# One layer of a sequence model on eight cores: the calls of every engine in another order

## The chip, the cores and the metric

The kernel runs on the eight cores of one Trainium2 chip. Each core computes the whole layer for its own 128 of the 1,024 tokens, and no core talks to another. Core n reads the tokens up to its own last one, with zero rows put ahead of them, so that all cores run the same program on 1,024 rows. The metric is the device time of the slowest core in microseconds; a comparison of two kernels is made over several runs of both on one chip.

The engines are named as in the profile: PE is TensorE's matmul (PEld its weight load), DVE is VectorE, ACT is ScalarE, POOL is GpSimd and SP is SyncE, which here issues nearly every DMA.

## What is computed

The reference, cut to what matters:

```
h = x * rsqrt(mean(x*x) + eps) * norm_w                  # 1024 x 512
proj = h @ in_proj_w.T                                   # 8192 gate, 8192 hidden, 1024 B, 1024 C, 128 dt
hBC = silu(causal_conv(proj[hidden, B, C], 4 taps))
dt = softplus(dt + dt_bias); A = -exp(A_log)             # 128 heads of 64 channels, 8 groups, state 128
A_cs = cumsum(A * dt) within a chunk of 128 tokens
Y_diag = ((C @ B.T) * exp(segsum)) @ (hidden * dt)       # within the chunk
Y_off = C @ prev_states * exp(A_cs)                      # from all chunks ahead of it
y = (Y_diag + Y_off + D * hidden) * silu(gate)
y = y * rsqrt(mean over the group(y*y) + eps) * gnorm_w
x1 = layernorm(2 * x + y @ out_proj_w.T)
g, u = silu(x1 @ w_gate.T * s_gate), x1 @ w_up.T * s_up  # integer weights, 1376 wide
out = layernorm(x1 + (g * u) @ w_down.T * s_down)
```

All in float32. A core needs the output of its own 128 tokens alone, but the states of every chunk ahead.

## The kernel before

**Tiles.** The projection is done in 72 tiles of 128 output channels by 1,024 tokens: 8 groups of one B tile and 8 hidden tiles (`N_TILES`, `is_b`). Two tiles make a *duo*; there are 36 (`DUOS`). C, the gates and the output matter for the own chunk alone. "Half" h is half a group's channels, 512 (16 of them), and "pair" p is 256 channels (32).

**High and low parts.** A product of float32 operands is made in three passes, high by high, high by low and low by high. ScalarE makes the high part of an operand by a copy (`split_hi`, `quarters_hi`, `gate_hi`, `split_out_hi`, `hidden_hi`, `cb_high`, `high_part`), GpSimd the low part by a subtraction (`split_lo`, `quarters_lo`, `gate_lo`, `split_out_lo`, `hidden_lo`), VectorE that of a few.

**Duos 0 to 5** (`FAST` = 6) multiply each tile plainly: `project(k, hf)`, 12 matmuls of 512 columns for each half of the tokens. **Duos 6 to 35** do a duo by seven products of 6 such matmuls in place of eight. GpSimd makes four weight combinations (`combine`, three instructions), and some partial results are copied or added within PSUM: `seed_late` (ScalarE, line 854) copies product 1's result for product 3 to add to, `keep_p5` (ScalarE) saves product 2's, `add_fourth` and `add_early` (VectorE, lines 1344 and 1350) make what products 5, 6 and 7 add to. Product 6 ends the duo's first tile, product 7 the second; each counts up `tile_done`.

**A tile's way.** `first_tap(k)` (ScalarE, 909) copies the tile out of PSUM with one tap and the bias; `taps(k)` (VectorE, 1250) adds the three others from PSUM, and with its last one the bank is free; `silu(k)` (ScalarE, 915); `turn(k)` on TensorE, eight transposes, or for a B tile the products with C (16 recorded matmuls); `hidden(m)` (VectorE, from 1322) weights the turned tile and `hidden_hi`, `hidden_lo` split it, or `cb_high`, `cb_low` do for a B tile. A tile may not be turned until the one before has been taken.

**Small jobs.** `prefix(p)`: 21 matmuls of 256 columns, the state's part of a pair, taken by `from_prefix` (VectorE). `within_chunk(h)`, here "diag": the part within the chunk, taken by VectorE's `within_chunk`; it needs `spans(h)` (ScalarE, eight Relus, 959), `decays(h)` (ScalarE, an Exp, 964) and `mixes(h)` (VectorE, 1356). `project_gate(h)`: 24 matmuls of 256 columns, taken by `gate_silu(h)`. `project_c(g)`, taken by `c_first_tap`, `c_taps`, `c_silu`. `turn_y(h)` ("yt") after `gated(h)` (GpSimd), taken by `high_part` and `low_part`. `out_proj(h)`: 12 matmuls, taken by `add_out` and, once in a group, `add_group` (VectorE, 1410) into `acc`, after `square_sum` (ScalarE) and `root` (GpSimd). The small jobs share two PSUM banks in the order of `MISC_JOBS`, so each waits until the job before last has been taken.

**Order.** Each engine runs its own instruction stream in order, and waits are semaphores. The order of the calls comes from `jobs(j, slot)` and `turns(j, slot)` and a few tables of phases: a pattern of nine duos (two groups) that repeats, with four slots in a duo. In the loop TensorE does products 1 and 2, slot A, products 3 and 4, slot B, products 5 and 6, slot C, product 7, slot D; a turn stands in A and in B, a gate, diag or output job in C, a prefix or output job in D. ScalarE, VectorE, GpSimd and SyncE follow loops of their own over the same tables, each with a fixed place for each kind of call. After the loop come `LAST_JOBS`, and the feed-forward part in 11 steps with its weights loaded late.

Of the kernel before, what the change touches and what calls it, by code (L numbers as in the profile page):

```python
# [18 lines left out]
ALU = mybir.AluOpType  # L19
# [6 lines left out]
P = 128  # L26
# [40 lines left out]
SP_STEPS = 8  # L67
# [35 lines left out]
def turns(j, slot):  # L103

    if j == 1:
        return {"C": [0], "D": [1]}.get(slot, [])
    if j > 1 and slot == "A":
        return [2 * j - 2]
    return [2 * j - 1] if j > 1 and slot == ("B" if j >= FAST else "C") else []


def jobs(j, slot):

    i, phase = j // DUO_PERIOD, j % DUO_PERIOD
    h, p, g = 4 * i, 8 * i, 2 * i
    table = {
        0: {"B": [("yt", h - 2)] + [("c", 0)] * (j == 0), "C": [("diag", h - 1)], "D": [("prefix", p - 2)]},
        1: {"C": [("out", h - 2)], "D": [("prefix", p - 1)]},
        2: {"B": [("yt", h - 1)], "C": [("gate", h)], "D": [("prefix", p)]},
        3: {"A": [("out", h - 1)], "C": [("diag", h)], "D": [("prefix", p + 1)]},  # L120
        4: {"A": [("c", g + 1)], "B": [("yt", h)], "C": [("gate", h + 1)], "D": [("prefix", p + 2)]},
        5: {"A": [("out", h)], "C": [("diag", h + 1)], "D": [("prefix", p + 3)]},
        6: {"B": [("yt", h + 1)], "C": [("gate", h + 2)], "D": [("out", h + 1)]},
        7: {"C": [("diag", h + 2)], "D": [("prefix", p + 4)]},
        8: {"A": [("c", g + 2)], "C": [("gate", h + 3)], "D": [("prefix", p + 5)]},
    }
    return [(kind, n) for kind, n in table[phase].get(slot, []) if n >= 0 and (kind != "c" or n < GROUPS)]


def at_phase(j, phase, n, per):  # L130

    m = j // DUO_PERIOD * per + n
    return [m] if j % DUO_PERIOD == phase and 0 <= m else []


def half_of(j, phases):

    return [h for phase, n in phases.items() for h in at_phase(j, phase, n, 4) if h < HALVES]


GATE_SPLITS = {1: 0, 3: 1, 5: 2, 7: 3}
OUT_SPLITS = {2: -1, 4: 0, 8: 2}
OUT_SPLITS_LATE = {5: 1}
FIRST_OUT = 2
SPANS = {2: 0, 4: 1, 6: 2, 8: 3}
DECAYS = {3: 0, 5: 1, 7: 2, 0: -1}
GATED = {0: -2, 2: -1, 4: 0, 6: 1}
ROOTS = {3: -1, 7: 1}
SUMS = {3: -1, 8: 1}


LAST_JOBS = [("turn", N_TILES - 2), ("prefix", PAIRS - 2), ("turn", N_TILES - 1), ("yt", H1), ("diag", H2), ("prefix", PAIRS - 1),
             ("last_yt", 0), ("out", H1), ("last_yt", 1), ("out", H2)]
# [3 lines left out]
MISC_JOBS = [job for j in range(DUOS) for slot in "ABCD" for job in jobs(j, slot)]  # L157
MISC_JOBS += [job for job in LAST_JOBS if job[0] in ("prefix", "yt")]
Y_JOBS = [job for j in range(DUOS) for slot in "CD" for job in jobs(j, slot) if job[0] in ("prefix", "diag")]
Y_JOBS += [("prefix", PAIRS - 2), ("diag", H2), ("prefix", PAIRS - 1)]  # L160


def build(nc, x, valid, norm_w, in_w, params, dt_bias, a_log, d_heads, out_w, w_ffn, s_ffn, s_down, out):
    cs_rows = nc.dram_tensor("cs_rows", (HEADS, P), F32).ap()

    with ExitStack() as ctx:
# [317 lines left out]
        def _(sp):  # L484
# [37 lines left out]
            def load_behind(j, slot):  # L522

                for kind, n in jobs(j, slot):
                    if kind == "gate" and n + 1 < HALVES:
                        load_gate(n + 1)
                    elif kind == "out" and n + 1 < H1:
                        load_out(n + 1)
                    elif kind == "diag" and n + 2 < HALVES:
                        load_cs(n + 2)  # L530
                    elif kind == "c" and n + 1 < GROUPS:
                        load_c(n + 1)

# [20 lines left out]
            load_behind(0, "B")  # L554
# [7 lines left out]
            for j in range(1, DUOS):  # L562
                load_behind(j, "A")
                load_behind(j, "B")
                if 2 * j + 4 < N_TILES:
                    load_tile(2 * j + 4)
                load_behind(j, "C")
                if 2 * j + 5 < N_TILES:
                    load_tile(2 * j + 5)
                load_behind(j, "D")  # L570
                if j >= DUOS - 2:
                    load_out(j - DUOS + HALVES)

            sp.dma_start(s_cols[:, :], s_ffn).then_inc(scales_loaded, 16)
# [14 lines left out]
        def _(pool):  # L589
# [56 lines left out]
            def quarters_lo(j):  # L646

                pool.wait_ge(comb_ready, j - FAST + 1)
                pool.wait_ge(whi_ready, 2 * j + 1)
                nc.gpsimd.tensor_tensor(w_lo[:, j % 2, 0:768], w_raw[:, j % 2, 0:768], w_hi[:, j % 2, 0:768].bitcast(F32),  # L650
                                        ALU.subtract).then_inc(wlo_ready, 1)
                pool.wait_ge(whi_ready, 2 * j + 2)
                nc.gpsimd.tensor_tensor(s_lo[:, j % 2, :], s_raw[:, j % 2, :], w_hi[:, j % 2, 768:].bitcast(F32),  # L653
                                        ALU.subtract).then_inc(wlo_ready, 1)
# [8 lines left out]
            def first_token_sums():  # L663
                pool.wait_ge(hlo_ready, 2 * K_TILES)
                pool.wait_ge(sp_dve, SP_STEPS)
                token_sum(0, t_f[:, 0, :, :], h_hi[:, low, early].bitcast(F32), h_hi[:, low, later].bitcast(F32), ALU.subtract)
                token_sum(1, t_f[:, 1, :, :], h_lo[:, low, early].bitcast(F32), h_lo[:, low, later].bitcast(F32), ALU.subtract)

            def second_token_sum():
                pool.wait_ge(weight_ready, 1)  # L670
                token_sum(2, t_f[:, 0, :, :], t_f[:, 0, :, :], t_f[:, 1, :, :], ALU.add)

            def third_token_sums():
                token_sum(3, t_f[:, 1, :, :], h_hi[:, high, early].bitcast(F32), t_f[:, 0, :, :], ALU.add)
                token_sum(4, t_f[:, 1, :, :], t_f[:, 1, :, :], h_lo[:, high, early].bitcast(F32), ALU.add)

            def more_token_sums():
                token_sum(5, t_f[:, 2, :, :], h_hi[:, low, later].bitcast(F32), t_f[:, 1, :, :], ALU.add)
                token_sum(6, t_f[:, 2, :, :], t_f[:, 2, :, :], h_lo[:, low, later].bitcast(F32), ALU.add)

            def fourth_token_sum():
                token_sum(7, t4_f, h_hi[:, high, later].bitcast(F32), t_f[:, 1, :, :], ALU.subtract)
                token_sum(8, t4_f, t4_f, h_lo[:, high, later].bitcast(F32), ALU.add)
# [24 lines left out]
            def gated(h):  # L708
                pool.wait_ge(diag_ready, h + 1)
                pool.wait_ge(off_ready, 2 * h + 2)  # L710
# [24 lines left out]
            def gate_splits(j):  # L735
# [1200 lines left out]
```

## Time and profile before

| | us |
|---|---|
| median of 3 runs | 757.39 |
| lowest and highest | 756.07, 768.73 |
| span of the profiled execution | 755.3 |
| TensorE busy in it | 716.1 |
| GpSimd, VectorE, ScalarE busy | 591.8, 566.2, 558.1 |

Busy time of an engine is the time in which at least one of its instructions was recorded as under way, so a matmul whose tail runs on while the sequencer waits is counted as busy. The profile also tells the share of its full clock that TensorE was granted, and for idle time which instruction of which engine ended it.

### The profile page before, as it was taken

The numbers are of one execution on the slowest core, as the hardware profiler recorded it, in microseconds if no ns is written. First come the engines' busy times: TensorE is split into PE (matmuls) and PEld (weight loads), VectorE is DVE, ScalarE is ACT, GpSimd is POOL, SyncE is SP. The second block draws the span as 40 slices with busy tenths as digits, with TensorE's granted clock in tenths as the row PEclk, the third lists the DMA queues.
The fourth block names the chain that finished last, engine by engine and source line by source line (L and its number), as shares of the span: only waits on it lengthen the run. The fifth ranks groups of instructions, "written<-read, shape, count | busy, mean of one in ns | idle before, by whom it ended". The sixth has DMA issues, their size and how long they took to land.

```text
span 755.3 us, 11961 instructions; the slowest of 8 cores (751.9 to 755.5 us)
## 1 busy us (share of the span) xinstructions
PE 716.1 (95%) x4168; PEld 612.1 (81%) x4168; DVE 566.2 (75%) x900; ACT 558.1 (74%) x887; POOL 591.8 (78%) x416
## 2 busy tenths in 40 slices
PE   7999998999999989999999999999999999998996
PEld 6777886888888878888888788888888788877884
DVE  3696674778887887888977877888887877887743
ACT  5855968688777777888778688787868688878440
POOL 3369999969978979979978979979969889874500
PEclk8999999999999999999999999999999999999899
DMA  6421313242222423242322324243122323214920
GB/s 196 145 99 31 108 54 107 68 140 70 84 70 88 139 69 126 67 147 75 109 80 98 112 66 132 68 141 99 57 84 85 113 85 111 84 57 86 340 106 14
DMA packets 36571, 75.67 MB, mean 100 GB/s; under 512 B 4512, under 2 KB 5024, under 8 KB 36512
## 3 DMA queue, kind: packets, MB, share of 16 engines
q1 hardware_dynamic: 36512, 74.92, 31.4%
q8 instruction: 33, 0.54, 0.3%
q14 instruction: 26, 0.21, 0.1%
HBM read 74.57 MB, written 0.33 MB: 99 GB/s over the span
## 4 chain that ended last, share of the span: by engine, by line
DVE 31%; PE 28%; ACT 18%; issue 15%; POOL 6%; DMA 1%; ACTq 0%; DVEq 0%; POOLq 0%
DVE conv L1250 23%; PE proj L1610 12%; ACT conv L909 4%; PE proj L1564 4%; ACT decay L959 3%; PE misc L1564 3%; DVE hs_f L1322 2%; PE turn L1721 2%; PE turn L1723 2%; ACT w_hi L833 2%; ACT wo_hi L1023 1%; ACT y_hi L986 1%; PE misc L1744 1%; POOL t_lo L659 1%; DVE y L1370 1%
## 5 line engine op out<-in xcount | busy, mean ns | idle before, releaser
L1250 DVE SCALAR_TENSOR_TENSOR conv<-proj,par,conv 128x1023 f32<-128x1023 f32 (+2 forms) x216 | 275.1, 1280 | 58.8 <-ACT conv L909 53.6
L696 POOL TENSOR_TENSOR hs_lo<-hs_f,hs_hi 128x896 fp32r<-128x896 f32 x63 | 135.1, 2144 | 16.8 <-ACT hs_hi L944 16.8
L909 ACT ACTIVATE conv<-proj,par 128x1024 f32<-128x1024 f32 x72 | 86.5, 1202 | 31.5 <-PE proj L1610 30.2
L1610 PE MATMUL proj<-h_hi,w_hi 128*128 128x512 f32 x240 | 97.1, 404 | 8.6 <-DVE conv L1250 8.5
L915 ACT ACTIVATE conv<-conv 128x1024 f32<-128x1024 f32 x72 | 76.4, 1061 | 29.0 <-DVE conv L1250 28.8
L1610 PE MATMUL proj<-h_lo,w_hi 128*128 128x512 f32 x240 | 94.8, 395 | 0.0
L1322 DVE TENSOR_TENSOR hs_f<-turn,weight 128x512 f32<-128x512 f32 (+1 forms) x128 | 73.5, 616 | 15.0 <-PE turn L1723 15.0
L650 POOL TENSOR_TENSOR w_lo<-w_raw,w_hi 128x768 fp32r<-128x768 f32 x30 | 59.3, 1977 | 32.2 <-ACT w_hi L831 32.2
L706 POOL TENSOR_TENSOR g_lo<-g_raw,g_hi 128x512 fp32r<-128x512 f32 x64 | 82.2, 1318 | 0.0
L1610 PE MATMUL proj<-t_hi,w_hi 128*128 128x512 f32 x180 | 76.1, 423 | 5.8 <-ACT proj L854 5.8
L653 POOL TENSOR_TENSOR s_lo<-s_raw,w_hi 128x1024 fp32r<-128x1024 f32 x30 | 72.2, 2407 | 0.0
L1610 PE MATMUL proj<-t_hi,s_lo 128*128 128x512 f32 x180 | 71.2, 395 | 0.0
L1610 PE MATMUL proj<-h_hi,w_lo 128*128 128x512 f32 x180 | 71.1, 395 | 0.0
L1610 PE MATMUL proj<-t_lo,w_hi 128*128 128x512 f32 x180 | 71.1, 395 | 0.0
L724 POOL TENSOR_TENSOR wo_lo<-wo_raw,wo_hi 128x512 fp32r<-128x512 f32 x56 | 70.8, 1300 | 0.0
L944 ACT ACTIVATE hs_hi<-hs_f 128x896 fp32r<-128x896 f32 x64 | 60.6, 947 | 12.0 <-DVE hid_dt L1328 10.4
L1723 PEld LDWEIGHTS turn<-ident,conv 128*128 128x128 f32 x512 | 59.6, 141 | 11.5 <-ACT conv L915 3.2
L1723 PE MATMUL turn<-ident,conv 128*128 128x128 f32 x512 | 66.4, 273 | 2.3 <-ACT conv L915 2.3
L854 ACT ACTIVATE proj<-proj 128x512 f32<-128x512 f32 x30 | 17.5, 582 | 63.0 <-DVE conv L1250 63.0
L1564 PE MATMUL misc<-hs_hi,cb_hi 128*128 128x256 f32 x224 | 63.3, 283 | 0.0
L1564 PE MATMUL misc<-hs_lo,cb_hi 128*128 128x256 f32 x224 | 63.0, 281 | 0.0
L1564 PE MATMUL misc<-hs_hi,cb_lo 128*128 128x256 f32 x224 | 63.0, 281 | 0.0
(226 smaller groups left out, 1886.4 us busy)
## 6 DMA issues: line engine op xcount, KB each, us to landing
w_raw<-in_w SPq DMA_DIRECT2D x72, 256.0 KB, 3.0
g_raw<-in_w SPq DMA_DIRECT2D x64, 256.0 KB, 4.1
wo_raw<-out_w SPq DMA_DIRECT2D x56, 256.0 KB, 4.1
f_raw<-w_ffn SPq DMA_DIRECT2D x11, 768.0 KB, 15.1
decay<-cs_rows SPq DMA_DIRECT2D x16, 512.0 KB, 3.9
xs<-x SPq DMA_DIRECT2D x4, 512.0 KB, 8.0
w_c<-in_w SPq DMA_DIRECT2D x8, 256.0 KB, 2.7
s_raw<-out_w SPq DMA_DIRECT2D x4, 256.0 KB, 3.5
```

The source lines that it names most:

```text
L653: nc.gpsimd.tensor_tensor(s_lo[:, j % 2, :], s_raw[:, j % 2, :], w_hi[:, j % 2, 768:].bitcast(F32), ALU.subtract).then_inc(wlo_ready, 1)
L696: nc.gpsimd.tensor_tensor(hs_lo[:, p % 2, :, part], hs_f[:, p % 2, :, part], hs_hi[:, p % 2, :, part].bitcast(F32), ALU.subtract).then_inc ...
L706: nc.gpsimd.tensor_tensor(flat(g_lo[:, q, :, :]), flat(g_raw[:, q, :, :]), flat(g_hi[:, q, :, :]).bitcast(F32), ALU.subtract).then_inc(glo ...
L724: nc.gpsimd.tensor_tensor(lo, out_raw(t)[0], hi.bitcast(F32), ALU.subtract).then_inc(wolo_ready, 1)
L909: nc.scalar.activation(conv[:, k % CONV_SLOTS, :], proj[bank_of(k)][:, :], ACT.Identity, scale=tap_col(g, ct, TAPS - 1), bias=bias_col(g, ...
L915: nc.scalar.activation(ct, ct, ACT.Silu).then_inc(silu_ready, 1)
L944: nc.scalar.activation(hs_hi[:, p % 2, :, part], hs_f[:, p % 2, :, part], ACT.Copy).then_inc(hshi_ready, 1)
L1250: nc.vector.scalar_tensor_tensor(dst[:, back:], src[:, 0:TOKENS - back], tap_col(g, ct, TAPS - 1 - back), dst[:, back:], ALU.mult, ALU.add)\
L1322: nc.vector.tensor_tensor(per_head(hs_f[:, p % 2, c0:c1, m % 2 * P:m % 2 * P + P], True), src, wt, ALU.mult)
L1564: ins = nc.tensor.matmul(out_ap, lhs[a](i), rhs[b](i), start=j == 0, stop=j == len(products) - 1)
L1610: ins = nc.tensor.matmul(dst, (quarter_hi, quarter_lo)[a](j, n, i), tokens[b](i), start=start and i + a + b == 0, stop=i + a == 2, skip_gr ...
L1723: ins = nc.tensor.transpose(dst, chunk, ident[:, :])
```

## The change

The tables `turns`, `jobs`, `half_of`, the phase tables and `LAST_JOBS` go, and with them the loops over duos on all five engines. The calls of each engine stand one after the other, with their numbers. `MISC_JOBS` and `Y_JOBS` are lists. The helpers compute what they did; four are cut so that parts can be placed alone: `quarters_hi` and `quarters_lo` into `_a` (the 768 columns of the weights as loaded) and `_b` (the 1,024 of the combinations), the products by twos into seven, the token sums into nine. Some helpers wait for their semaphores in another order. The work, the buffers and the number of instructions are the same.

What moves, by engine:

- TensorE: 18 of the 30 duos of the loop keep their order. In duo 8 `project_c` stands ahead of the turn. In duos 14, 23 and 32 diag stands behind product 7. In 13, 14, 22, 23, 30, 31, 32 the second turn stands between products 3 and 4; in 7, 11, 20 and 29 behind product 5, and `turn_y` of 11, 13, 20, 22, 29 and 31 beside product 5. In 20 and 29 the first turn stands between products 1 and 2. Before the loop some turns, `project_gate(0)` and `(1)` and `within_chunk(1)` change places with a half projection. At the end `within_chunk(15)` stands before `turn_y(14)` and `out_proj(14)` before both last turns.
- ScalarE: `quarters_hi_a` is issued early, in many duos right behind `silu` and in eight of them (of the duo after next) ahead of `seed_late`; `quarters_hi_b` often behind the first `first_tap`; `spans` behind it in duo 11; gates and outputs are split one by one between other calls. `gate_silu` and `square_sum` move by one or two places.
- VectorE: the order of hidden, prefix, add_out, mixes, add_group and add_early changes within a duo; in duo 34 `within_chunk` stands behind both taps.
- GpSimd: the low parts are spread; `root` comes up to a duo earlier.
- SyncE: tables and gates are loaded up to three or four tiles earlier or later.

Duos 8 to 12 of ScalarE, VectorE and TensorE from the diff, and the start and end where they matter ("+" lines alone; the "-" lines are the loops that the listing above shows):

```diff
+            silu(0)
+            c_first_tap(0)
+            first_tap(1)
+            gate_hi(0)
+            split_hi(4)
+            silu(1)
+            first_tap(2)
+            gate_hi(1)
+            c_silu(0)
+            tables()
+            cb_high(0)
+            gate_hi(2)
+            silu(2)
+            split_hi(5)
+            first_tap(3)
+            hidden_hi(0)
+            split_hi(6)
+            gate_hi(3)
...
+            square_sum(0)
+            hidden_hi(6)
+            first_tap(9)
+            spans(1)
+            gate_silu(1)
+            silu(9)
+            decays(1)
...
+            seed_late(8)
+            c_first_tap(2)
+            silu(15)
+            split_out_hi(10)
+            keep_p5(8)
+            hidden_hi(12)
+            quarters_hi_a(9)
+            split_out_hi(11)
+            spans(3)
+            first_tap(16)
+            quarters_hi_b(9)
+            hidden_hi(13)
+            first_tap(17)
+            c_silu(2)
+            silu(16)
+
+            seed_late(9)
+            keep_p5(9)
+            gate_silu(3)
+            silu(17)
+            quarters_hi_a(10)
+            decays(3)
+            hidden_hi(14)
+            high_part(2)
+            hidden_hi(15)
+            first_tap(18)
+            gate_hi(16)
+            quarters_hi_b(10)
+            gate_hi(17)
+            first_tap(19)
+            square_sum(2)
+            silu(18)
+            quarters_hi_a(11)
+
+            seed_late(10)
...
+            high_part(3)
+            quarters_hi_a(12)
+            quarters_hi_b(12)
+            first_tap(22)
+            square_sum(3)
+            spans(4)
+            hidden_hi(18)
+            first_tap(23)
...
+            spans(15)
+            decays(15)
+            hidden_hi(60)
+            first_tap(70)
+            hidden_hi(61)
+            gate_silu(15)
+            first_tap(71)
+            silu(70)
```

VectorE in duo 12, and before it:

```diff
-                add_fourth(j)
-                for h in half_of(j, DECAYS):
-                    mixes(h)
-                behind(j, "A")
-                tile_features(2 * j - 1)
-                add_early(j)
-                behind(j, "B")
-                if j == DUOS - 1:
-                    mixes(H2)
-                else:
-                    for h in half_of(j, SUMS):
-                        add_group(h // 2)
-                taps(2 * j)
...
+            add_fourth(12)
+            add_out(3)
+            mixes(4)
+            hidden(20)
+            add_group(1)
+            add_early(12)
+            taps(24)
+            within_chunk(4)
+            taps(25)
```

TensorE ahead of the loop, in duo 14 and at the end:

```diff
+            project(9, 1)
+            project_gate(1)
+            prefix(2)
+            project(10, 0)
+            turn(8)
+            out_proj(0)
...
+            product_1(14)
+            product_2(14)
+            turn(26)
+            out_proj(4)
+            product_3(14)
+            turn(27)
+            product_4(14)
+            product_5(14)
+            product_6(14)
+            product_7(14)
+            within_chunk(5)
+            prefix(11)
...
+            turn(71)
+            within_chunk(15)
+            turn_y(14)
+            prefix(31)
+            out_proj(14)
+            turn_last_y(0)
+            turn_last_y(1)
+            out_proj(15)
```

## Rows read from the trace of the kernel before

**Rows 1.** The page's first line.

```profile
span 755.3 us, 11961 instructions; the slowest of 8 cores (751.9 to 755.5 us)
```

**Rows 2.** Busy time by stretch: PE, PEld, DVE, ACT, POOL, then clock, DMA share, GB/s.

```profile
130.00:690.00 560.00, 544.87 (x3203) 468.80 (x3202) 449.66 (x702) 439.80 (x685) 483.45 (x330) 1.00 0.29 93
```

**Rows 3.** TensorE's waits from 40 to 130 us: total, times, longest.

```profile
PE misc L1773 <- ACT gate L977: 3.3, 1, 3.3
PE proj L1564 <- DVE conv L1250: 2.3, 2, 1.9
```

**Rows 4.** TensorE's waits from 130 to 690 us.

```profile
PE proj L1610 <- DVE conv L1250: 8.4, 9, 1.8
PE proj L1610 <- ACT proj L854: 6.6, 17, 1.1
```

**Rows 5.** Timeline of TensorE, duos 13 and 14: start, us, instruction, idle before it.

```profile
281.09 0.28 PE L1564 MATMUL misc<-g_hi,h_hi 128*128 128x256 f32 x1
...
283.92 0.39 PE L1610 MATMUL proj<-h_hi,w_hi 128*128 128x512 f32 x1
...
288.37 0.47 PE L1610 MATMUL proj<-h_hi,w_hi 128*128 128x512 f32 x1 [0.50 <-DVE conv L1250]
...
291.25 1.03 PE L1723 MATMUL turn<-ident,conv 128*128 128x128 f32 x8
```

**Rows 6.** The chain that ended last, 88 to 100 us: start, us, what.

```profile
90.41 1.73 PE misc L1744 x16
...
95.00 2.39 PE misc L1564 x21
```

**Rows 7.** Busy time by stretch, columns as in rows 2.

```profile
61.00:71.00 10.00, 8.14 (x34) 6.30 (x33) 6.09 (x8) 5.83 (x7) 9.92 (x6) 0.83 0.08 26
119.00:129.00 10.00, 6.72 (x27) 5.20 (x26) 5.87 (x12) 6.92 (x9) 9.56 (x7) 0.83 0.01 2
```

**Rows 8.** Timeline of ScalarE in duo 8.

```profile
186.22 2.44 ACT L959 ACTIVATE decay<-decay,cs 128x128 f32<-128x128 f32 x8
...
190.45 1.19 ACT L909 ACTIVATE conv<-proj,par 128x1024 f32<-128x1024 f32 x1
```

**Rows 9.** Groups by line, form apart: count, busy us, mean ns, idle before them.

```profile
L1250 DVE SCALAR_TENSOR_TENSOR conv<-proj,par,conv 128x1023 f32<-128x1023 f32 x72 | 92.1, 1279 | 54.8 <-ACT conv L909 54.7
...
L854 ACT ACTIVATE proj<-proj 128x512 f32<-128x512 f32 x30 | 17.5, 582 | 63.8 <-DVE conv L1250 63.8
```

**Rows 10.** Timeline of ScalarE ahead of tile 3's first tap.

```profile
55.67 2.19 ACT L971 ACTIVATE g_hi<-g_raw 128x512 fp32r<-128x512 f32 x4
...
60.66 0.94 ACT L944 ACTIVATE hs_hi<-hs_f 128x896 fp32r<-128x896 f32 x1
61.50 1.19 ACT L909 ACTIVATE conv<-proj,par 128x1024 f32<-128x1024 f32 x1
```

**Rows 11.** Timeline of ScalarE ahead of the silu of gate 1.

```profile
114.73 2.44 ACT L959 ACTIVATE decay<-decay,cs 128x128 f32<-128x128 f32 x8
...
123.21 0.58 ACT L977 ACTIVATE gate<-misc 128x512 f32<-128x512 f32 x1
```

**Rows 12.** Timeline of TensorE: the start of product 3 in duo 9.

```profile
200.14 0.50 PE L1610 MATMUL proj<-t_hi,w_hi 128*128 128x512 f32 x1 [0.49 <-ACT proj L854]
```

**Rows 13.** Timeline of ScalarE ahead of the silu of tile 70.

```profile
690.64 1.28 ACT L915 ACT_TABLE_LOAD   x1
```

**Rows 14.** VectorE and GpSimd at 263 us; durations (min/median/max) of mixes and accumulations.

```profile
262.17 2.38 POOL L653 TENSOR_TENSOR s_lo<-s_raw,w_hi 128x1024 fp32r<-128x1024 f32 x1
...
263.08 2.01 DVE L1410 SCALAR_TENSOR_TENSOR acc<-out_half,cols,acc 128x512 f32<-128x512 f32 x1
...
L1356 DVE SCALAR_TENSOR_TENSOR decay<-decay,cb x16: 1224/1708/2533, 88.0 to 685.5; 128x1024 f32<-128x1024 f32 x16
...
L1410 DVE SCALAR_TENSOR_TENSOR acc<-out_half,cols,acc x7: 742/747/2012, 189.4 to 709.8; 128x512 f32<-128x512 f32 x7
```

**Rows 15.** From issue to landing of the projection's weight loads.

```profile
DMA to landing us min/median/max: 2.4/3.0/12.0
```

More of the change, by code:

```diff
@@ L100 @@
 H1, H2 = HALVES - 2, HALVES - 1
[L103 to L127, printed above, removed]
@@ new lines, in _ @@
+            silu(11)
+            quarters_hi_a(7)
+            keep_p5(6)
+            spans(2)
+            high_part(1)
+            hidden_hi(8)
+            quarters_hi_b(7)
+            first_tap(12)
+            gate_silu(2)
+            hidden_hi(9)
+            first_tap(13)
+            square_sum(1)
+            gate_hi(12)
+            silu(12)
+            seed_late(7)
+            silu(13)
+            keep_p5(7)
+            gate_hi(13)
+            decays(2)
+            hidden_hi(10)
@@ new lines, in _ @@
+            low_part(1)
+            taps(12)
+            taps(13)
+            hidden(10)
+            add_fourth(7)
+            add_out(1)
+            mixes(2)
+            hidden(11)
+            add_early(7)
+            taps(14)
+            within_chunk(2)
+            taps(15)
+            hidden(12)
+            from_prefix(4)
+            add_fourth(8)
+            c_taps(2)
+            add_group(0)
+            add_early(8)
+            hidden(13)
+            taps(16)
+            taps(17)
@@ new lines, in _ @@
+            low_part(5)
+            taps(30)
+            taps(31)
+            hidden(26)
+            add_out(5)
+            add_fourth(16)
+            mixes(6)
+            hidden(27)
+            add_early(16)
+            taps(32)
+            within_chunk(6)
+            taps(33)
+            hidden(28)
+            from_prefix(12)
+            add_fourth(17)
+            add_group(2)
+            c_taps(4)
+            add_early(17)
+            hidden(29)
+            taps(34)
+            taps(35)
@@ new lines, in _ @@
+            add_out(6)
+            add_early(20)
+            low_part(7)
+            hidden(34)
+            taps(40)
+            taps(41)
+            from_prefix(16)
+            hidden(35)
+            add_fourth(21)
+            add_out(7)
+            mixes(8)
+            hidden(36)
+            add_group(3)
+            add_early(21)
+            taps(42)
+            within_chunk(8)
+            taps(43)
+            hidden(37)
+            from_prefix(17)
+            add_fourth(22)
@@ new lines, in _ @@
+            low_part(9)
+            taps(48)
+            taps(49)
+            hidden(42)
+            add_fourth(25)
+            mixes(10)
+            hidden(43)
+            add_out(9)
+            add_early(25)
+            taps(50)
+            within_chunk(10)
+            taps(51)
+            hidden(44)
+            from_prefix(20)
+            add_fourth(26)
+            c_taps(6)
+            add_group(4)
+            add_early(26)
+            hidden(45)
+            taps(52)
+            taps(53)
@@ new lines, in _ @@
+            add_out(10)
+            hidden(50)
+            low_part(11)
+            add_early(29)
+            taps(58)
+            taps(59)
+            from_prefix(24)
+            hidden(51)
+            add_out(11)
+            add_fourth(30)
+            mixes(12)
+            hidden(52)
+            add_early(30)
+            add_group(5)
+            taps(60)
+            within_chunk(12)
+            taps(61)
+            hidden(53)
+            from_prefix(25)
+            add_fourth(31)
```

1910 lines of the change are left out of this document (1537 added, 373 removed).

## The prediction

> **What bounds the kernel now.** I read the page first: the profiled execution spans 755.3 us [rows 1]. Then the busy time by stretch [rows 2]: from 130 to 690 us, where pairs of tiles ("duos" 6 to 35) run one like the other, TensorE is busy 544.9 of 560 us at full clock, and no other engine is over 483.5. TensorE sets the pace; what a new order can give back is its idle time and what follows from it. So I took TensorE's waits next. Before the loop there are two that matter, 3.3 us for a gate's silu and 2.3 us for the taps [rows 3]. In the loop there are nine waits for the taps (8.4 us) and seventeen for the copy `seed_late` (6.6 us) [rows 4]. Of those 15.0 us the reader is to see two things. They are small and many. And a wait costs more than its idle time, as a matmul's tail runs under it: in duo 13 the last product starts at 283.92 [rows 5], its 6 matmuls take 1.40, the prefix job behind takes 2.39 [rows 6], so the next duo should start at 287.71; it starts at 288.37 with 0.50 us of idle time shown [rows 5]. The loss is 0.66 us. A third thing is the clock: in 61 to 71 and in 119 to 129 us the granted share is 0.83 [rows 7], full speed for two thirds and the 1.2 GHz level for 3.4 us of each, right after the two waits of [rows 3]. Work done in 3.4 us at half speed would have taken 1.7, so each costs about 1.7 us more.
>
> **The loop's two rings.** From one duo to the next, product 6 ends a tile: ScalarE's first tap (1.19 [rows 8]), VectorE's three taps (1.28 each [rows 9]), and the next duo's product 1 may start. Product 7 ends the second tile; its taps queue behind the first tile's, then `seed_late` (0.58 [rows 9]) lets product 3 start. Ring A, product 6 to the next product 1, takes 1.2 + 3.9 = 5.1 us with its handovers 5.3. TensorE has a job, product 7 and a job between: with a gate 2.83 [rows 5] + 1.40 + 2.39 = 6.6, with a diagonal 1.7 [rows 6] + 1.40 + 2.39 = 5.5. Ring B, product 6 to the next product 3, takes 1.2 + 7.8 + 0.6 and handovers, 9.8 us; TensorE has the same plus products 1 and 2 (2.9) and a turn (0.8; 1.03 with its tail) [rows 5]: 10.3 with a gate, 9.2 with a diagonal, 0.8 more where another small job stands in. So ring B is short by about 0.6 in duos with a diagonal and no second job, whatever the order; the other waits come from what ScalarE or VectorE does ahead of a tap. That is what the change moves. The part that stays is priced at nothing gained.
>
> **The change, part by part.**
> (a) *Gate highs spread at the start.* `first_tap(3)` starts at 61.50, behind four gate copies in a row (2.19 us from 55.67) and a hidden copy [rows 10]. In the new order two of the copies are issued earlier, one and the hidden copy (0.94, 0.84 net of overlap) behind it: 3 x 0.52 + 0.84 = 2.4 us earlier, against a wait of 1.9 us idle, about 2.1 in starts. The wait goes, and its clock loss with it: 2.1 + 1.6 = 3.7 us. `project_gate(0)` now stands ahead of `turn(3)` on TensorE and one hidden low stands ahead of its last low part on GpSimd; I take no wait for it. Were it to wait, its price is one such instruction, some 2 us.
> (b) *`gate_silu(1)` ahead of `silu(9)`.* `out_proj(0)` needs the bank that this silu frees; it runs at 123.21, since ScalarE did the span table (2.44 us), then the first tap, and waited for its taps [rows 11]. TensorE had come to `out_proj(0)` 3.3 us before [rows 3], at about 120.5, and the gate product ends a prefix job, half a projection and a turn (2.4 + 2.8 + 0.8 us) ahead of that, at about 114.5. The new order puts the tap ahead of the table and the silu right behind it: 114.7 + 1.1 + 2.4 = 118.2, in time. 3.5 us of wait and 1.7 of clock: 5.2 us.
> (c) *Ring A.* Six waits of about 0.5 idle, 0.66 in starts. In 13, 22, 31 the weights' first high part (0.8 us) is done earlier and one copy of the output weights leaves the place ahead of the first tap; that is more than 0.66, which goes whole. In duo 11 a span table of 2.44 us stood before the tap and now stands behind it: 0.66 too. In 20 and 29 the table stays ahead of the tap, one output copy fills an idle gap and the hidden copy comes a little sooner; I take 0.4 of the 0.66. That makes 4 x 0.66 + 2 x 0.4 = 3.4 us. In duos 12, 21, 30 the wait is 1.8 idle (1.9 late) and comes from VectorE, where mix, add_out, hidden, add_early and add_group stand ahead of the taps. The same work stays ahead of them, only add_out fills the 0.6 us in which VectorE waited for the mix, and in duo 30 stands a duo earlier: 3 x 0.6 = 1.8. In 12 and 21 add_early, on which product 7 waits, now stands behind add_group; product 7 will wait about a microsecond there, and product 1 less by as much. Sum 5.2.
> (d) *Ring B.* Duos 8, 17, 26: the first tap starts at 190.45, some 1.8 us after the span table's end [rows 8], with both weight copies between; the next product 3 waits 0.49 idle [rows 12], 0.74 in starts. With the copies taken out of the way ring B fits in 10.3: 3 x 0.74 = 2.2. Duos 15, 24, 33, where a hidden copy moves behind the tap: 3 x 0.46 = 1.4. Duo 6 (diagonal job behind the projection): 1.0. Duo 34, where the diagonal's addition no longer stands between the two taps: 0.8. Sum 5.4. The 0.74 in duos 14, 23, 32 stays.
> (e) Duos 16, 25, 34, short by 0.46 for what ScalarE does ahead of the first tap: in 16 and 25 the same set of calls stays there, nothing gained; in 34 one gate copy of 0.5 us goes behind: 0.2.
> (f) *The end.* `gate_silu(15)` goes ahead of `silu(70)`, and a table load of 1.28 us [rows 13] leaves the chain to `turn(70)`; the gate silu itself (0.58) goes in. But a diagonal job now stands before `turn_y(14)`, and the first last turn behind `out_proj(14)`, which brings the last high parts later by about a microsecond. I take 1.0 gained out of the bounds -1 and +4.
> (g) *What the new order itself makes late.* Every VectorE, ScalarE and GpSimd queue is reordered in 30 duos, and I can't find each meeting. The nearest rows are the waits of [rows 4], 26 in 30 duos: nothing at the low end, as much again as (c) to (e), 10.8, at the other. I take 3.0, one wait of the common size (0.66) every seven duos or so, because the jobs on TensorE keep their order in 18 of 30 duos and I found no ring short there.
> SyncE's loads keep their set; tables and gates move by three or four tiles, and land a duo before use. The wait order inside a helper changes nothing that a row shows: nothing, hidden as all waits must end anyway.
>
> Sum: 3.7 + 5.2 + 5.2 + 5.4 + 0.2 + 1.0 - 3.0 = 17.7 us. 755.3 - 17.7 = 737.6 for the profiled execution. The median of the runs is 757.4, 2.1 above the span: forecast 739.7 us.
>
> Beside (c): VectorE's addition into the accumulator, 0.74 at its quickest, took 2.01 when GpSimd's 2.38 us subtraction had begun before it [rows 14], and the mix lies between 1.22 and 2.53 us. The Trainium skill, SBUF - State Buffer, section "SBUF: two separate sides", says that the two engines share a port pair which one holds for a whole instruction, so that a VectorE instruction with two SBUF inputs stands still while GpSimd's runs; the trace agrees. By that rule (c) is no fixed 1.8 but depends on which GpSimd instruction runs at the time. Beside (f): the Trainium skill, ScalarE: Activation LUTs, section "What ACT_TABLE_LOAD costs", puts a change of set at some 2.66 us with a drain, where the row has 1.28; by the page (f) would be an estimated 1.4 us more and the time 738.3. I use the row.
>
> **The rivals.**
> R1, *the rings give nothing back.* A wait taken from ring A comes again at ring B, which has the same taps behind it, so of (c) to (e) only duo 6 stays. For it: 17 of the 26 waits are ring B's [rows 4], and the diagonal duos are short anyway. Against it: a gate duo has 0.5 us to spare. 755.3 - 3.7 - 5.2 - 1.0 = 745.4, median 747.5.
> R2, *VectorE and GpSimd meet more often.* The 16 mixes go from 1.7, their median, to 2.5 us, and the four or more accumulations at 0.75 to 2.0 [rows 14]: 16 x 0.8 + 4 x 1.3 = 18.0 us, all in front of taps. For it: adjacent quarters are pulled apart and hidden lows put between. Against it: only 3 of 9 duos have VectorE as the limit. 737.6 + 18.0 = 755.6, median 757.7. The page named above is its rule.
> R3, *slower: the weights' high part waits for its DMA ahead of `seed_late`.* In eight duos `quarters_hi_a` of the duo after next stands before `seed_late`, and its load is issued only when product 7 has ended. From there to product 3 TensorE has 2.39 + 2.9 + 0.8 = 6.1 us; less the copies (0.75 and 0.58) the load must land within 4.7 us. The median landing is 3.0, the largest 12.0 [rows 15]. Each microsecond beyond costs up to 8. From 4.7 + 17.7 / 8 = 6.9 us on it eats the whole gain; at 8 us it is 3.3 x 8 = 26 us, and the median 766. For it: gate loads and span tables are in the same queues. Against it: 6.9 us in each of eight duos is more than twice the median of all 72 landings.
>
> **How the numbers follow.** Forecast case 0.60, R1 0.24, R2 0.08, R3 0.08. A measurement tells 2% from no change, so the bounds are 742.2 and 772.5. The forecast case reaches from 732 (nothing in (g), 4 more at the end) to 745; 0.47 of its 0.60 lies below 742.2, and a half failed R1 adds 0.03: faster 0.50. R3 with landings over 9 us: slower 0.03. Same 0.47. The range runs from 731 to 753, which takes in the forecast case and R1 and half of what lies between R1 and R2.
>
> **What would show it.** (a), (b): the two waits of [rows 3] and the dips of [rows 7] gone, and the first duo of the loop about 10 us earlier. (c): waits for taps three and not nine, each about 1 us. (d): seed waits about ten, those behind gate duos gone. (g): waits on lines that had none, above all on product 7 or 5. R1: as many seed waits, longer ones. R2: a mean mix over 2 us. R3: ScalarE's weight copy ended by a DMA. The forecast is wrong if the loop from duo 6 to 35 shortens by less than 6 us or the end grows by more than 3.

## The result, and the profile after

The new kernel took 745.55 us in the median of 5 runs (742.26 to 746.25), 0.983 of the kernel before (95% interval 0.980 to 0.986), so 1.7% faster. Forecast were 739.7 us, 2.3% faster. The profiled execution spans 740.5 us, where 737.6 was forecast for it. In some executions, of the kernel before as of later ones, some cores had a mean granted clock well under 0.98 and took longer; the ratio leaves those executions out, and the experiments below are read on the other cores, which are named.

The first view, span and clock of each core, tells most of the result.

```profile
core 0: 729.5 us, clock 0.991
core 1: 739.9 us, clock 0.987
core 2: 729.4 us, clock 0.996
core 3: 732.1 us, clock 0.991
core 4: 732.1 us, clock 0.995
core 5: 731.7 us, clock 0.994
core 6: 729.9 us, clock 0.996
core 7: 740.5 us, clock 0.987
```

Before, all cores ended within 3.6 us [rows 1]. Now six end at 729 to 732 us, well under the forecast, and two at 740, and the metric is the slowest core. In the five runs of the new kernel 8 of 40 cores took 739.9 us or more, one or two in each run. Only the first of these runs has a trace; what its two slow cores lose can be seen in TensorE's timeline on core 7 (core 1 shows the same wait of 9.97 us):

```profile
92.56 3.65 PE L2826 MATMUL misc<-hid_dt,decay 128*128 128x64 f32 x16 [9.97 <-DVE decay L2155]
```

and in its busy time by stretch, columns as in [rows 2]:

```profile
80.00:90.00 10.00, 2.59 (x16) 1.99 (x14) 10.00 (x1) 4.16 (x7) 10.00 (x8) 0.81 0.00 0
90.00:100.00 10.00, 7.44 (x26) 6.65 (x27) 8.40 (x12) 0.00 (x0) 1.33 (x2) 0.51 0.23 76
```

TensorE waits 10.0 us at the first diagonal job for the first mix (`mixes(0)`, VectorE), and in these 20 us the mean granted clock is 0.66, so it is at its lower level, half speed, for 20 x 0.34 x 2 = 13.6 us, some 7 of them with work. On core 2 there is no such wait and the clock stays at 1.00. The same mix, first on core 7, then on core 2:

```profile
79.65 12.76 DVE L2155 SCALAR_TENSOR_TENSOR decay<-decay,cb 128x1024 f32<-128x1024 f32 x1 [2.88 <-ACT decay L1302]
```

```profile
79.65 2.15 DVE L2155 SCALAR_TENSOR_TENSOR decay<-decay,cb 128x1024 f32<-128x1024 f32 x1 [2.86 <-ACT decay L1302]
```

And GpSimd beside it, core 7 and then core 2:

```profile
76.93 3.79 POOL L808 TENSOR_TENSOR wo_lo<-wo_raw,wo_hi 128x512 fp32r<-128x512 f32 x3
80.68 1.29 POOL L695 TENSOR_TENSOR w_lo<-w_raw,w_hi 128x512 fp32r<-128x512 f32 x1
81.93 2.08 POOL L780 TENSOR_TENSOR hs_lo<-hs_f,hs_hi 128x896 fp32r<-128x896 f32 x1
83.97 1.26 POOL L695 TENSOR_TENSOR w_lo<-w_raw,w_hi 128x512 fp32r<-128x512 f32 x1
85.19 1.26 POOL L808 TENSOR_TENSOR wo_lo<-wo_raw,wo_hi 128x512 fp32r<-128x512 f32 x1
86.41 4.92 POOL L790 TENSOR_TENSOR g_lo<-g_raw,g_hi 128x512 fp32r<-128x512 f32 x4
```

```profile
76.92 3.80 POOL L808 TENSOR_TENSOR wo_lo<-wo_raw,wo_hi 128x512 fp32r<-128x512 f32 x3
80.67 2.27 POOL L695 TENSOR_TENSOR w_lo<-w_raw,w_hi 128x512 fp32r<-128x512 f32 x1
```

On both cores the mix begins while GpSimd's third output low (`split_out_lo(2)`) runs. On core 2 it gets its turn at 80.67, and it is GpSimd's next instruction that stands still (2.27 in place of 1.29). On core 7 GpSimd goes on, eight more instructions without a gap, until it needs a hidden high that itself hangs on VectorE; its row ends at 91.33, and the mix 1.08 later.

Apart from that, the waits of TensorE in the loop, core 7, 130 to 680 us (total, times, longest), against 15.0 us for taps and `seed_late` before [rows 4]. They come to 2.9 us: none is for the taps, where three were forecast, and three are for the seed, where about ten were:

```profile
PE turn L2805 <- ACT conv L1253: 0.6, 1, 0.6
PE proj L2685 <- ACT proj L1192: 0.6, 3, 0.2
PE proj L2685 <- POOL s_lo L736: 0.6, 3, 0.3
PE misc L2855 <- POOL wo_lo L808: 0.6, 1, 0.6
PE misc L2826 <- issue: 0.3, 1, 0.3
PE proj L2685 <- DVE proj L2149: 0.2, 1, 0.2
```

The balance by stage, from the starts of TensorE's jobs in the timeline (the loop runs from product 1 of duo 6 to product 1 of duo 35; for the new kernel's core 7 these rows):

```profile
143.37 0.47 PE L2685 MATMUL proj<-h_hi,w_hi 128*128 128x512 f32 x1
...
660.24 0.47 PE L2685 MATMUL proj<-h_hi,w_hi 128*128 128x512 f32 x1
```

| us | before, core 3 | new, core 7 | new, core 2 | forecast change |
|---|---|---|---|---|
| to projection of tile 1 | 31.5 | 28.5 | 28.5 | 0 |
| from there to the loop | 111.3 | 114.9 | 101.5 | -8.9 |
| loop, duos 6 to 34 | 530.7 | 516.9 | 518.8 | -7.8 |
| duo 35 and the end | 82.1 | 80.3 | 80.6 | -1.0 |
| span | 755.5 | 740.5 | 729.4 | -17.7 |

The first line is no effect of the order: it was 27.9 us on core 5 of the kernel before. The start gave what was forecast (-9.8 on core 2), then 13.4 us were lost on core 7. The loop gave 13.8 us on core 7 in place of 7.8, and between 10.5 and 14.1 over the eight cores.

### The profile page after: what moved, and what is told of

It reads as the page before. It is cut to its first block, busy times and chain, and to the rows that moved or that the text cites. A ratio compares the mean times of both kernels' runs of the same rounds, so it can differ in the third digit from the quotient of the medians.

```text
span 740.5 us, 11961 instructions; the slowest of 8 cores (729.4 to 740.5 us)
## 1 busy us (share of the span) xinstructions
PE 711.5 (96%) x4168; PEld 609.0 (82%) x4168; DVE 574.5 (78%) x900; ACT 557.9 (75%) x887; POOL 594.5 (80%) x416
## 4 chain that ended last, share of the span: by engine, by line
PE 57%; DVE 14%; issue 9%; ACT 9%; POOL 7%; DMA 3%; SPq 1%; POOLq 0%; DVEq 0%; ACTq 0%
PE proj L2685 29%; PE misc L2639 10%; DVE conv L2049 10%; PE turn L2805 5%; PE proj L2639 4%; DMA w_raw<-in_w 3%; ACT conv L1247 2%; POOL wo_lo L808 2%; PE misc L2826 2%; DVE decay L2155 2%; PE turn L2803 1%; PE misc L2855 1%; POOL s_lo L736 1%; PE misc L2857 1%; PE misc L2856 1%
## 5 line engine op out<-in xcount | busy, mean ns | idle before, releaser
L780 POOL TENSOR_TENSOR hs_lo<-hs_f,hs_hi 128x896 fp32r<-128x896 f32 x63 | 139.7, 2221 | 32.8 <-ACT hs_hi L1282 32.7
L790 POOL TENSOR_TENSOR g_lo<-g_raw,g_hi 128x512 fp32r<-128x512 f32 x64 | 84.3, 1341 | 0.0
L732 POOL TENSOR_TENSOR w_lo<-w_raw,w_hi 128x768 fp32r<-128x768 f32 x30 | 57.4, 1912 | 1.5 <-POOL s_raw L727 0.4
L2685 PEld LDWEIGHTS proj<-h_hi,w_hi 128*128 128x128 f32 x240 | 45.1, 188 | 10.8 <-issue 1.4
```

The costliest lines, as they stand in the source:

```text
L780: nc.gpsimd.tensor_tensor(hs_lo[:, p % 2, :, part], hs_f[:, p % 2, :, part], hs_hi[:, p % 2, :, part].bitcast(F32), ALU.subtract).then_inc ...
L790: nc.gpsimd.tensor_tensor(flat(g_lo[:, q, :, :]), flat(g_raw[:, q, :, :]), flat(g_hi[:, q, :, :]).bitcast(F32), ALU.subtract).then_inc(glo ...
L2685: ins = nc.tensor.matmul(dst, (quarter_hi, quarter_lo)[a](j, n, i), tokens[b](i), start=start and i + a + b == 0, stop=i + a == 2, skip_gr ...
```

## The experiments

"e1" and so on are the new kernel with the edits that are named; e2 and e3 stand on the new kernel itself, all from e4 on include e1's wait. The loop's length is always product 1 of duo 6 to product 1 of duo 35. The whole times of the single runs are 746.50 us (e2), 748.20 (e3), 756.22 (e5), 752.56 (e6), 736.10 (e9) and 736.79 (e10); of several runs, lowest to highest, 748.23 to 756.30 (e7), 745.62 to 747.18 (e8), 762.74 to 792.60 (e11), 747.60 to 785.70 (e13) and 761.43 to 761.70 (e14). In e4 to e8, e11, e13 and e14 most of them hold cores at a lower granted clock, so for these the lengths of stretches on undisturbed cores are compared and not the whole times.

**e1, a gap in GpSimd's row.** One wait more, before the low part of tile 8:

```diff
             def split_lo(n):
                 pool.wait_ge(whi_ready, n + 1)
+                if n == 8:
+                    pool.wait_ge(mix_ready, 1)
```

> The new kernel with one wait added: GpSimd waits for the first mix (VectorE, about 80 us) before the low part of tile 8. Theory: on two of eight cores the first mix lost the port to a GpSimd row without a gap and took 12.8 us in place of 2.1; TensorE then waited 10.0 us and ran about 3.5 us longer at half clock. With the wait the row has a gap: the mix takes at most 2.3 us on all eight cores, all cores end between 729 and 733 us, the time is 734 to 736. Rival (a fixed stall of VectorE, code or memory, that has nothing to do with GpSimd): a core or two still with a mix of 12.8 us, and the time stays at 742 to 746.

736.67 us in the median of 4 runs (736.44 to 739.18), 0.9735 of the kernel before (0.9707 to 0.9763). The mix took 2.14 to 2.17 us on all eight cores, which end between 727.3 and 735.0 us, and in the other three runs no core took over 737.4. The one wait gives 8.9 us or 1.2% back. It makes GpSimd stand from the end of its third output low until the mix is done.

**e2 and e3, the row shorter and longer.**

```diff
 e2          split_out_lo(3)
-            for t in range(4, 8):
-                gate_lo(t)
             hidden_lo(4)
+            for t in range(4, 8):
+                gate_lo(t)
 e3          split_lo(9)
+            token_sums(7)
             split_out_lo(3)
             gate_lo(4)
             gate_lo(5)
+            token_sums(8)
```

> The new kernel with the four gate lows (4 to 7) behind hidden low 4 and not ahead of it, so GpSimd's row without a gap ends about 4.9 us earlier (86.4 and not 91.3 us). Theory of the row: where the first mix loses, it takes 7.9 us and TensorE waits 5.1. Rival, a stall of fixed length: 12.8 us again, a wait of 10.0. On cores where it wins: 2.1 us as before.

> The new kernel with token sums 7 and 8 (2.4 us each) moved forward into GpSimd's row, which then ends about 4.7 us later. Theory of the row: where the first mix loses, it takes 17.5 us and TensorE waits 14.7. Rival, a stall of fixed length: 12.8 and 10.0 us again.

One core lost in each: core 5 in e2, core 1 in e3. Their mixes:

```profile
81.44 7.88 DVE L2164 SCALAR_TENSOR_TENSOR decay<-decay,cb 128x1024 f32<-128x1024 f32 x1 [2.86 <-ACT decay L1311]
```

```profile
79.58 17.32 DVE L2164 SCALAR_TENSOR_TENSOR decay<-decay,cb 128x1024 f32<-128x1024 f32 x1 [2.87 <-ACT decay L1311]
```

7.9 and 17.5 us were expected, 7.88 and 17.32 measured, and TensorE waited 5.1 and 14.5. The stall lasts as long as GpSimd's row, so it is no stall of a fixed length. Over the new kernel, e2 and e3 the mix began 1.02 to 1.11 us ahead of the end of GpSimd's third output low on all 24 cores, and 4 of them lost; the losers (1.04 to 1.09) lie among the others. In the kernel before it began 0.60 to 0.63 us ahead of such an end, and none of the eight lost.

**e4, the loop's order of before.** With e1's wait, the new start and the new end.

> The wait of e1, the new start and the new end, but in the loop (duos 6 to 34) the calls of TensorE, ScalarE, VectorE and GpSimd in the order of the kernel before. From product 1 of duo 6 to product 1 of duo 35 the kernel before took 530.7 us, the new one 516.8 and 518.9 on two cores. Theory: the gain there is the order's, so this takes 529 to 532, and the kernel is 11 to 13 us slower than e1. Rival (R1 of the prediction, the rings give nothing back, and the gain came with the earlier start): it takes 520 or less.

769.24 us in the median of 4 runs (768.25 to 781.74), which is no fair comparison. One wait is of the splice: `turn_y(1)` for `gated(1)`, 6.1 us in duo 6 on all eight cores, and 7 to 11 us behind it the six cores 2 to 7 fell to a granted clock of 0.81 for 163 us. Cores 0 and 1 did not. That the wait caused this phase is not shown: in e11 and e14 cores 2 and 3 alone had it, behind a wait of 3.1 us that the others had too. On cores 0 and 1 duos 8 to 34 took 495.3 us, as in the kernel before (496.0) and not as in e1 (481.8 to 486.9), and each duo has its old length to 0.1 us. The loop's gain is the order's and not the earlier start's, and R1 falls.

**e5, e6, e7, e10, e11, e13, one or two engines' loop order of before.** Each is e1 with the calls named in its expectation in the old order.

> As e1 (the new kernel with the one wait), but ScalarE's calls of the loop, duos 6 to 34, in the order of the kernel before; the other engines keep the new order. In e1 the loop took 516.7 to 521.8 us on the eight cores, in the kernel before 530.7, in e4, with all four orders back, duos 8 to 34 took as long as before (495.3). Theory (the steps of the prediction): the waits were what ScalarE does ahead of the first taps, so this order alone takes back 7 us or more: 525 to 530. Rival: the gain is VectorE's and GpSimd's (fewer meetings at their port): under 522.

> As e1, but VectorE's calls of the loop in the order of the kernel before. Theory: it costs in duos 12, 21 and 30 alone, where add_out stood behind the mix: 0.6 to 1.9 us in each, loop 519 to 524. Rival (the port): those duos go back to 20.45 us, from 18.5, and mixes there take 2.5 us again.

> As e1, but GpSimd's calls of the loop in the order of the kernel before (gated(1) alone stays ahead of the combinations of duo 7). Theory: GpSimd ends no wait of TensorE before, so nothing: 517 to 521 as in e1. Rival (the port): its row of 2.4 us subtractions meets mix and accumulation again, duos 12, 21 and 30 lose about a microsecond each, and the loop takes 521 or more.

> As e1, but TensorE's jobs of the loop in the order of the kernel before. Neither ScalarE's (e5), VectorE's (e6) nor GpSimd's (e7) old order alone brought the 20.45 us of duos 12, 21 and 30 back; they stayed near 18.5 to 19.2. If it is the place of the turns, they take 20 us or more here. If it is the meetings at the port of VectorE and GpSimd, they stay under 19.5. Duos 14, 23 and 32, where the diagonal job goes ahead of product 7 again: 19.5 in place of 20.0 if that place costs.

> As e1, but VectorE's and GpSimd's calls of the loop both in the order of the kernel before. Theory (the port): in duos 12, 21 and 30 the mix takes 2.5 us and the accumulation 2.0 again, as in the kernel before, and the duos 20 us or more. Rival (ScalarE's order is needed for it too, as it sets when the mix begins): under 19.5, mix and accumulation under 4 us together.

> As e1, but ScalarE's and GpSimd's calls of the loop both in the order of the kernel before. In e5, e7 and e11 GpSimd's subtraction for the weights' combinations in duo 30 began at 15.3 to 15.5 us of the duo, behind VectorE's accumulation; in the kernel before it began at 13.57 and the accumulation, begun at 14.49, took 2.0 us. Theory: the meeting needs ScalarE's early high part and GpSimd's order together, so here duos 12, 21 and 30 take 19.5 us or more and the accumulation about 2 us. Rival: it needs VectorE's old order too; under 19.3.

Medians over the undisturbed cores (e4: 0, 1; e5 to e7: 0 to 3; e11: without 2 and 3; else all), each from the start of product 1 to the next duo's. Duos 6 and 7 are left out, as joining the two orders itself costs up to 7 us there:

| us | before | e1 | e4 all | e5 ScalarE | e6 VectorE | e7 GpSimd | e10 TensorE | e11 V+G | e13 S+G |
|---|---|---|---|---|---|---|---|---|---|
| duos 8 to 34 | 496.0 | 483.6 | 495.3 | 492.5 | 486.4 | 488.5 | 485.1 | 491.1 | 492.9 |
| duo 12 | 20.45 | 19.10 | 20.38 | 18.51 | 19.18 | 19.78 | 19.14 | 19.79 | 18.48 |
| duo 24 | 18.32 | 18.11 | 18.26 | 18.31 | 17.95 | 19.44 | 18.39 | 19.44 | 17.56 |
| duo 27 | 17.23 | 16.37 | 17.26 | 16.87 | 17.00 | 16.83 | 16.33 | 16.93 | 18.20 |
| duo 30 | 20.47 | 18.48 | 20.37 | 18.53 | 18.59 | 18.49 | 18.47 | 18.61 | 20.36 |
| duo 31 | 19.31 | 18.51 | 19.31 | 19.40 | 18.74 | 18.53 | 18.51 | 18.90 | 19.01 |
| duo 32 | 19.46 | 19.99 | 19.48 | 20.79 | 19.99 | 19.99 | 19.73 | 19.99 | 20.36 |

ScalarE's order is worth most, 8.9 of 11.7 us, as expected. GpSimd's is worth 4.9, where nothing was expected. Nearly all of it is in duos 15, 24 and 33, which take 1.3 to 1.6 us more each (duo 24: 19.44 in place of 18.11). At the end of each of them, at the next duo's product 1, TensorE waits 1.6 us for GpSimd's last low part of the weights, though on core 3 of the kernel before no wait of the loop named GpSimd. TensorE's waits in e7, core 0, 130 to 690 us:

```profile
PE proj L2675 <- POOL s_lo L717: 5.8, 6, 1.6
```

VectorE's order is worth 2.8 and TensorE's 1.5, both less than the spread over e1's cores (5.1), so by their sums alone neither is certain. They don't add up (8.9 + 2.8 + 4.9 + 1.5 = 18.1): each order fits the others. In duos 12, 21 and 30 VectorE's old order (e6) costs 0.1, so add_out's place was not the cause, and TensorE's old order (e10) at most 0.2, so the turns' place alone was not either. No single old order and not the two of e11 bring duo 30's 20.4 us back, but ScalarE's and GpSimd's together do: in e13's duo 30 the accumulation takes 2.61 us beside GpSimd's subtraction. In duos 12 and 21 the two don't meet like that and the duos stay at 18.5, so that expectation held in one of three.

**e14, one copy moved on the old order.** e4 without its splice wait, and in duos 12, 21 and 30:

```diff
-            quarters_hi_b(31)
             first_tap(60)
+            quarters_hi_b(31)
```

> As e4 (the wait of e1, the new start and end, all four orders of the kernel before in the loop), with gated(1) ahead of the combinations of duo 7, which takes e4's wait of 6.0 us away, and one thing changed in the loop: in duos 12, 21 and 30 ScalarE's quarters_hi_b of the next duo stands behind the first tap, as in the new kernel. Theory (the port): GpSimd's subtraction of 2.4 us then begins behind the accumulation, which takes under 1 us, and these three duos fall from 20.4 to 19.2 or less, the others stay as in e4. Rival (the five calls of VectorE are simply too long): 20.2 or more.

Duo 30 took 19.11 us (cores 0, 1, 4 to 7) in place of 20.37, duos 12 and 21 mostly 19.1, and the others what they took in e4. VectorE's timeline on core 0:

```profile
576.72 2.52 DVE L2121 SCALAR_TENSOR_TENSOR decay<-decay,cb 128x1024 f32<-128x1024 f32 x1 [0.56 <-ACT decay L1292]
...
581.82 0.73 DVE L2175 SCALAR_TENSOR_TENSOR acc<-out_half,cols,acc 128x512 f32<-128x512 f32 x1
```

and in the kernel before, in the same duo, VectorE's timeline and then GpSimd's:

```profile
593.76 2.01 DVE L1410 SCALAR_TENSOR_TENSOR acc<-out_half,cols,acc 128x512 f32<-128x512 f32 x1
```

```profile
592.84 2.38 POOL L653 TENSOR_TENSOR s_lo<-s_raw,w_hi 128x1024 fp32r<-128x1024 f32 x1
```

2.01 - 0.73 = 1.28 us less, and the duo 1.26 shorter: the accumulation no longer meets the subtraction, since that waits for the copy, which now stands behind the tap (it begins 15.4 us into the duo and not 13.6). So in each of the three duos this one meeting explains 1.3 us of the loss.

**e8 and e9, steps (b) and (a) undone.** e8: `spans(1)` ahead of `first_tap(9)`, `gate_silu(1)` behind `silu(9)`. e9: `gate_hi(0)` to `gate_hi(3)` in a row and `hidden_hi(0)` ahead of `first_tap(3)`.

> As e1, with ScalarE's spans(1) back ahead of first_tap(9) and gate_silu(1) back behind silu(9). From projection 1 to the loop e1 took 101.7 us on seven cores, the kernel before 111.2. Step (b) of the prediction: 3.5 us of wait at out_proj(0) and 1.7 at half clock come back, 106.9. Rival: the wait is shorter here, since the work ahead has moved; under 104, and no fall of the clock.

> As e1, with the first four gate copies of ScalarE back in one row and the first hidden copy back ahead of first_tap(3). Step (a) of the prediction: TensorE waits about 2.1 us for the taps again and runs 1.6 us longer at half clock, so projection 1 to the loop takes 105.4 us in place of 101.7. Rival, as step (b) went in e8 (half the size, no certain fall of the clock): 102.5 to 103.8.

From projection 1 to the loop e8 took 103.8 us on cores 0, 1 and 3 and 105.4 on core 2, e9 103.6 to 104.5; e1 has 101.7. TensorE's waits, e8 and e9 on core 0:

```profile
PE misc L2833 <- ACT gate L1317: 2.4, 1, 2.4
```

```profile
PE proj L2617 <- DVE conv L2027: 1.8, 1, 1.8
```

The waits come back at the places named, and the clock fell to its lower level for 3.4 us on two of twelve cores: e8's core 2 (its extra 1.6 us) of four undisturbed ones, and e9's core 5 (0.9 extra) of eight. On the others it stayed at 1.00. In the kernel before [rows 7] shows one core of eight. There every core had both waits, 1.8 to 1.9 and 3.3 us, but the clock fell behind the first on four cores (3, 5, 6 and 7) and behind the second on seven (all but 7). The four without the first fall saved little by it: cores 0, 1, 2 and 4 took 110.8 to 111.0 us to the loop, where 3, 5 and 6 took 111.2 to 111.3, since the four came earlier to the first diagonal job and waited 1.0 us there for the first mix. The one without the second fall took 109.7.

The whole time of e9, 736.10 us, is no longer than e1's 736.44 to 739.18: in this one run the rest of the kernel made up for the 1.9 us.

**e12, two more moves.** In duos 14, 23 and 32 the diagonal job stands ahead of product 7 again, and in duo 20 two copies of output weights stand behind `seed_late(20)`, where in e1 one of them waited for its load. ScalarE's and TensorE's waits in e1, core 1, 370 to 400 us:

```profile
ACT wo_hi L1363 <- DMA wo_raw<-out_w: 2.8, 1, 2.8
```

```profile
PE proj L2687 <- ACT proj L1194: 1.5, 1, 1.5
```

> A version that may beat both: e1, with the diagonal job of duos 14, 23 and 32 back ahead of product 7 (19.5 us in the kernel before, 20.0 in the new one: 0.5 us each), and in duo 20 two copies of the output weights behind the late seed, as one of them waited 1.1 to 2.8 us for its load on every core of e1 (duo 20 took 17.5 to 19.1, expected 17.5 to 17.8). Together 2 to 3 us on the slowest core: 734 us. Rival: the taps of duo 14, 23, 32 are late either way, 20.0 again, and the load's wait moves to the next duo.

735.49 us in the median of 4 runs, 0.9714 of the kernel before (0.9698 to 0.973): the best figure, but not to be told from e1's. Duos 14, 23, 32 took 19.7 us (20.0 and 19.5 were the two cases), duo 20 the same 18.09 on all cores, in place of 17.5 to 19.1. Duo 14 had been at 19.7 already, and duo 20's median was 18.05, so of the 2 to 3 us that were expected duos 23 and 32 gave 0.3 each, and duo 20 became even over the cores but not shorter in the median.

## Why the prediction was right and wrong

The direction was right and the time lies within the range, and R2's place, VectorE and GpSimd at their port, is where the cost came from. That the profiled span missed by only 2.9 us is luck: from projection 1 to the loop core 7 lost 3.6 us where 8.9 less was forecast, the loop gave 6.0 more than forecast, the end 0.8, and 3.0 came in the first 30 us, which no step names. The prediction's own signs of being wrong, a loop gain under 6 us or an end longer by 3, did not look at the place that failed. R1's 747.5 lies nearer to 745.55 than the forecast does, but by coincidence, as e4 shows. What failed:

- **The price of a meeting, in "Beside (c)" and R2.** I took VectorE's instruction to be held up for at most the GpSimd instruction that it meets: 1.22 to 2.53 us for a mix, 0.8 more each in R2, and nothing in the forecast. The Trainium skill, SBUF - State Buffer, section "SBUF: two separate sides", has the pair held for the whole instruction, and most meetings here agree (2.0 to 2.5 us). But the new kernel, e2 and e3 show that the hold-up can go on over a whole row of instructions without a gap: 12.8, 7.9 and 17.3 us, by the row's length. Without e1's wait this cost 13.4 us on the core that sets the time, 10.0 of wait and the rest at the lower clock. The sum put it at nothing. R2, a cost spread over 16 mixes, did not come: over e1's cores they take 27.7 to 30.5 us in all, before 27.8 to 29.4, and the seven accumulations 7.2 to 8.1 in place of 9.0. On core 7 of the new kernel the mean mix is 2.4 us, over R2's sign of 2, but by this one mix alone.
- **The loop, (c) to (g): 13.8 on core 7 and not 7.8** (13.5 by the sum of the duos' medians over all cores, which are used here). Product 1's waits in duos 11, 20, 29 and 13, 22, 31 were sized well (forecast 3.4; 1.9 + 2.4 = 4.3 by the duos' medians). Under-sized was the term for duos 12, 21 and 30: 3 x 0.6 for add_out, and 5.4 came. e6 puts add_out back behind the mix and loses 0.1 in duo 30; e14 shows 1.3 of its 2.0 to be the meeting of accumulation and subtraction. I had named that rule, and left it out of the sum; what the rest of the 2.0 is stays open. Also (e): duos 16, 25 and 34 gained 1.8, forecast 0.2 and, for duo 34 in (d), 0.8. And duos 9, 18 and 27 gained 2.0, where no step names them. Missed in the other direction: duos 15, 24, 33 gained 0.4 and not 1.4, duos 8, 17, 26 gained 1.4 and not 2.2, duos 14, 23, 32 lost 1.3, duos 6 and 7 gained nothing of 1.0. The duos that became longer did so by 2.0 in all, against (g)'s 3.0, which was a choice between bounds and no working.
- **(a) and (b), the clock's part.** 8.9 forecast, 9.8 came on core 2. But undoing them gives back only 1.9 and 2.1 us. The idle times were right in (a) (1.8 against 1.9), smaller in (b) (2.4 against 3.3, as TensorE's jobs ahead had moved too), and the clock's 1.7 us each did not come back. So the sum fits better than its terms. Part of it is the reading of [rows 7]: the fall of the clock behind (a)'s wait is on four of the eight cores of the kernel before, and brings them to the loop only 0.2 to 0.5 us later, so of (a)'s 1.6 us of clock no more than that was to be had.
- **R3** did not come as told: the weights' high parts waited at most 0.8 us for a load. The same mechanism did at another row, the output weights in duo 20, and is one of the reasons why the loop now takes 516.7 to 521.8 us on e1's cores, where the kernel before had 530.6 to 531.0 on all but one (532.0).
- **The end**: 1.8 us less on core 7, forecast 1.0. No experiment took this part by itself.

What stays open: why VectorE loses the port on some cores and wins it on others at the same place of GpSimd's row, and why the same wait brings the clock down on some cores and not on others.

## What to carry to other kernels

Where VectorE has an instruction with two SBUF inputs on the critical path, look at GpSimd's row at that time: not at how long one instruction is, but at how long the row runs without a wait. In all four stalls traced the row ended only where GpSimd itself needed something from VectorE; a row that ends otherwise was not tried. A semaphore wait in the row, for the VectorE instruction, cost GpSimd 1.2 us, of which it lost 1.0 anyway where VectorE won, and took 9 us from the time. Look at all cores: a stall that four of 24 traced cores had, and by their times 8 of 40 in the new kernel's runs, is in nearly every run of eight cores. And when an order written out by hand is changed for one engine, the others' orders have to be fitted again; the gain of each alone doesn't add up.

## What I had not expected of the hardware

- A VectorE instruction that takes 1.2 us at its quickest took 17.3 us beside a row of GpSimd instructions of 1.2 to 2.3 us, and a meeting at the same place goes one way on core 7 and the other on core 2.
- In e4 six of eight cores had a granted clock of 0.81 over 163 us, from 7 to 11 us behind a wait of 6.1 us that all eight had; cores 0 and 1 were back at 1.00 within 20 us. In e11 and e14 the same phase came on cores 2 and 3 alone, for 162 us, and began on both within 0.2 us.
- A wait of 1.8 us was followed by 3.4 us at the lower clock on four of eight cores of the kernel before and on one of eight in e9, and one of 3.3 us on seven of eight.
